# Loading the rows behind all weights, with one wait for each kind of weight, in the first stage of a two-layer transformer kernel

### What is the reference?

```python
h = layernorm(x)                                   # over the last axis, 256 wide
q = rms_norm(h @ q_a_w, q_a_ln_w) @ q_b_w           # q_b_w: (192, 32 * 192)
ckv = h @ kv_a_w
kv = rms_norm(ckv[..., :64], kv_a_ln_w) @ kv_b_w    # kv_b_w: (64, 32 * 256)
...                                                # rope, causal softmax
x = x + out @ o_w                                  # o_w: (32 * 128, 256)
```

### What was edited?

The waits for a chunk are split by kind of weight: TensorE waits for the query weights before it turns them, for the key and value weights before it turns those, and for the output weights before it multiplies. The load of the rows is issued after the last chunk of the second trip. VectorE takes the statistics of the rows in the last group, after that group's copies and before its splits, and normalizes after the splits.

```diff
--- before.py
+++ after.py
@@ -104,7 +104,8 @@
         ps_q = [psum(f"ps_q{u}") for u in range(G)]
         ps_kv = [psum(f"ps_kv{u}") for u in range(G)]
 
-        raw_loaded, x_loaded = [sems(f"raw_loaded{n}") for n in range(U // L)], sems("x_loaded")
+        q_loaded, kv_loaded, o_loaded = ([sems(f"{t}_loaded{n}") for n in range(U // L)] for t in ("q", "kv", "o"))
+        x_loaded = sems("x_loaded")
         q_ready = sems("q_ready")
         kv_ready = sems("kv_ready")
         q_turned = sems("q_turned")
@@ -132,13 +133,12 @@
                     if i:
                         sp.wait_ge(lo_done, U * (i - 1) + L * (n + 1))
                     q1, q2, kv = (t[n][:].rearrange("p l h n -> p (l h n)") for t in (raw_q1, raw_q2, raw_kv))
-                    sp.dma_start(q1, wq_dram[i, n, 0:P]).then_inc(raw_loaded[n], 16)
-                    sp.dma_start(q2[0:64], wq_dram[i, n, P:QLR]).then_inc(raw_loaded[n], 16)
-                    sp.dma_start(q2[64:P], wq_dram[i, n, P:QLR]).then_inc(raw_loaded[n], 16)
-                    sp.dma_start(kv, kvb_dram[i, n]).then_inc(raw_loaded[n], 16)
-                    sp.dma_start(raw_o[n][:].rearrange("p l h n -> p (l h) n"), o_dram[i, n]).then_inc(raw_loaded[n], 16)
-                if i == 0:
-                    sp.dma_start(x_res[:], hbm["L0_attn_hidden_states"].rearrange("b (j p) d -> p (b j) d", p=P)).then_inc(x_loaded, 16)
+                    sp.dma_start(q1, wq_dram[i, n, 0:P]).then_inc(q_loaded[n], 16)
+                    sp.dma_start(q2[0:64], wq_dram[i, n, P:QLR]).then_inc(q_loaded[n], 16)
+                    sp.dma_start(q2[64:P], wq_dram[i, n, P:QLR]).then_inc(q_loaded[n], 16)
+                    sp.dma_start(kv, kvb_dram[i, n]).then_inc(kv_loaded[n], 16)
+                    sp.dma_start(raw_o[n][:].rearrange("p l h n -> p (l h) n"), o_dram[i, n]).then_inc(o_loaded[n], 16)
+            sp.dma_start(x_res[:], hbm["L0_attn_hidden_states"].rearrange("b (j p) d -> p (b j) d", p=P)).then_inc(x_loaded, 16)
             following.load(sp, hbm)
             sp.wait_ge(x_loaded, 16)
 
@@ -152,11 +152,11 @@
         @block.tensor
         def _(pe):
             for base in range(0, NH // 2, G):
-                loads = 80 * (base // U + 1)
+                trip = base // U + 1
                 for u in range(G):
                     n, m = (base + u) % U // L, u % L
                     if m == 0:
-                        pe.wait_ge(raw_loaded[n], loads)
+                        pe.wait_ge(q_loaded[n], 48 * trip)
                     if base:
                         pe.wait_ge(lo_done, base - G + u + 1)
                     for h in range(2):
@@ -165,6 +165,8 @@
                     last.then_inc(q_ready, 1)
                 for u in range(G):
                     n, m = (base + u) % U // L, u % L
+                    if m == 0:
+                        pe.wait_ge(kv_loaded[n], 16 * trip)
                     for h in range(2):
                         for part in range(2):
                             last = nc.tensor.transpose(ps_kv[u][:, 128 * h + 64 * part:128 * h + 64 * part + 64],
@@ -172,6 +174,8 @@
                     last.then_inc(kv_ready, 1)
                 for u in range(G):
                     n, m = (base + u) % U // L, u % L
+                    if m == 0:
+                        pe.wait_ge(o_loaded[n], 16 * trip)
                     pe.wait_ge(q_turned, base + u + 1)
                     pe.wait_ge(kv_turned, base + u + 1)
                     for h in range(2):
@@ -224,7 +228,7 @@
                     dve.wait_ge(kv_ready, base + u + 1)
                     nc.vector.tensor_copy(kv_t[u][:].rearrange("p h r n -> p (h r n)"), ps_kv[u][:, 0:256]).then_inc(kv_turned, 1)
                 if base == NH // 2 - G:
-                    layer_norm()
+                    statistics()
                 for u in range(G):
                     n, m, c = (base + u) % U // L, u % L, (base + u) % U
                     dve.wait_ge(hi_done, base + u + 1)
@@ -234,8 +238,8 @@
                     split(w1lo[:, i, c, :, 64:128], raw_q1[n][:, m, :, DN:DN + DR], w1hi[:, i, c, :, 64:128])
                     split(w2lo[:, i, c, :, 64:128], raw_q2[n][:, m, :, DN:DN + DR], w2hi[:, i, c, :, 64:128])
                     split(volo[:, i, c, :], ps_q[u][:, 0:D], vohi[:, i, c, :]).then_inc(lo_done, 1)
-                if base == NH // 2 - 2 * G:
-                    statistics()
+                if base == NH // 2 - G:
+                    layer_norm()
 
 
 def start_constants(nc, sems, ident, mask, exponent):
```

### What did one profiled run look like?

One profiled execution on the slowest core, in us unless ns is written; L12 is line 12 of the kernel. 1 busy time (PEld: TensorE's weight loads), 2 busy tenths in 40 slices (PEclk: granted clock), 3 DMA queues, 4 the chain that ended last, 5 costly groups with the idle time before them and its releaser, 6 DMA issues. The chain is left out here.

```text
span 2244.2 us, 47973 instructions
## 1 busy us (share of the span) xinstructions
PE 2015.1 (90%) x13206; PEld 1620.7 (72%) x13207; DVE 1466.3 (65%) x4547; ACT 1232.1 (55%) x3635; POOL 1002.0 (45%) x1526
## 2 busy tenths in 40 slices
PE   6869999999999999969699999999999995399992
PEld 5658887888888788857577778777787775367771
DVE  2766676666666676649577777777777767733335
ACT  3446666666666666644366666666666663233330
POOL 0124444444343444434355555555555551166661
PEclk9689999999999999999899999999999996599996
DMA  9140000000000000016600100100010005132225
GB/s 252 52 144 1 0 14 21 0 0 14 21 0 0 23 12 0 0 60 195 204 20 16 38 14 16 37 16 19 14 35 19 16 8 190 59 94 87 89 87 208
DMA packets 77780, 117.48 MB, mean 52 GB/s; under 512 B 13025, under 2 KB 57442, under 8 KB 77090
## 3 DMA queue, kind: packets, MB, share of 16 engines
q1 hardware_dynamic: 65794, 91.98, 13.4%
q0 software_dynamic: 7584, 20.72, 3.0%
q10 hardware_dynamic: 4352, 4.20, 0.6%
HBM read 78.73 MB, written 38.14 MB: 52 GB/s over the span
## 5 line engine op out<-in xcount | busy, mean ns | idle before, releaser
L680 POOL TENSOR_SCALAR la_probs<-la_probs,la_inverse 128x512 f32<-128x512 f32 (+3 forms) x512 | 262.9, 532 | 407.3 <-DVE la_inverse L981 407.3
L680 POOL TENSOR_SCALAR ga_probs<-ga_probs,ga_inverse 128x512 f32<-128x512 f32 (+3 forms) x512 | 263.0, 533 | 255.1 <-DVE ga_inverse L981 253.1
L973 DVE CUSTOM_DVE_ANT_0 la_probs<-la_ps_s,mask 128x512 f32<-128x512 f32 (+3 forms) x512 | 240.5, 489 | 200.1 <-PE la_ps_s L745 187.0
L973 DVE CUSTOM_DVE_ANT_0 ga_probs<-ga_ps_s,mask 128x512 f32<-128x512 f32 (+3 forms) x512 | 235.6, 483 | 150.6 <-PE ga_ps_s L745 149.3
L876 ACT ACTIVATE ga_probs<-ga_probs,ga_neg_max 128x512 f32<-128x512 f32 (+3 forms) x512 | 285.1, 557 | 60.9 <-DVE ga_neg_max L973 60.9
L876 ACT ACTIVATE la_probs<-la_probs,la_neg_max 128x512 f32<-128x512 f32 (+3 forms) x512 | 286.2, 559 | 28.9 <-DVE la_neg_max L973 28.8
L745 PE MATMUL la_ps_s<-la_keys,la_qt_hi 128*128 128x512 f32 (+3 forms) x1024 | 257.5, 339 | 6.5 <-DMA la_keys<-scratch_lk 4.9
L760 PE MATMUL ga_ps_t<-ident,ga_probs 128*128 128x128 f32 x1280 | 206.3, 276 | 1.5 <-ACT ga_probs_t L885 0.5
L760 PE MATMUL la_ps_t<-ident,la_probs 128*128 128x128 f32 x1280 | 202.7, 273 | 1.7 <-POOL la_probs L680 0.8
L667 POOL TENSOR_TENSOR ga_q_tok<-ga_rot_a,ga_rot_b 128x512 f32<-128x512 f32 x128 | 163.9, 1280 | 87.3 <-DVE ga_rot_b L956 87.3
L745 PE MATMUL ga_ps_s<-ga_keys,ga_qt_hi 128*128 128x512 f32 (+3 forms) x512 | 178.5, 361 | 16.3 <-DVE ga_neg_max L973 16.2
(11 more groups left out here) (315 smaller groups left out, 5198.2 us busy)
## 6 DMA issues: line engine op xcount, KB each, us to landing
ga_keys<-scratch_fk SPq DMA_DIRECT2D x32, 256.0 KB, 2.6
w_lo<-in_L_ffn_w SPq DMA_DIRECT2D x8, 1024.0 KB, 11.2
w_lo<-scratch_expert_rows SPq DMA_DIRECT2D x3, 2048.0 KB, 12.6
lw_raw_o<-in_L_attn_o_w SPq DMA_DIRECT2D x8, 512.0 KB, 11.6
x_res<-in_L_attn_hidden_states SPq DMA_DIRECT2D x2, 2048.0 KB, 20.9
ga_values<-scratch_fv SPq DMA_DIRECT2D x32, 128.0 KB, 2.0
lw_raw_q<-in_L_attn_q_b_w SPq DMA_DIRECT2D x8, 384.0 KB, 6.3
lw_raw_q<-in_L_attn_q_b_w SPq DMA_DIRECT2D x16, 192.0 KB, 7.0
```

The costliest lines, as they stand in the source:

```text
L680: last = nc.gpsimd.tensor_scalar(pr, pr, inverse[k % P_RING][:, c:c + 1], 1.0, ALU.mult, ALU.mult)
L973: nc.vector.tensor_tensor_reduce(out=probs[k % P_RING][:, P_OFF[q]:P_OFF[q] + nk], in0=ps_s[(3 * k + n) % 2][:, col:col + nk], in1=mask[:, ...
```

### What were the times without the change?

| quantity | value |
|---|---|
| median of three runs | 2243.46 us |
| the profiled execution, its own time | 2246.81 us |
| its span | 2244.2 us |
| mean granted TensorE clock | 0.945 |
| TensorE matmul busy | 2015.1 us, 90% |
| VectorE busy | 1466.3 us, 65% |
| ScalarE busy | 1232.1 us, 55% |
| GpSimd busy | 1002.0 us, 45% |
| HBM read, written | 78.73 MB, 38.14 MB |

### Faster or slower?

New time over old: 0.9962, so close to no change.

The changed kernel took 2237.72 us (median of 12 runs, 2234.85 to 2242.79), beside 2244.89 us for the kernel before (median of 12, 2235.49 to 2253.35). The ratio is 0.9962 with a 95% interval of 0.9948 to 0.9977: 8.5 us of 2243.46 us (0.38%; the two medians as they stand are 7.2 us apart), faster beyond the interval of the measurement and, by the point estimate, inside 0.5%. The fastest runs of the two kernels are nearly equal (2234.85 and 2235.49 us); what went is the long runs.

A forecast was written before the change was run, and what follows sets the result against it. Loads until 50 us, then VectorE's statistics, were taken to bound the first stage; after the change, the rows and VectorE's work behind them. Saving 12.3 us less 3.5 us nets 8.8 us: 2243.5 to 2234.7 us, range 2229 to 2240.

The forecast's parts named there:

- the finer waits: First stage, TensorE's waits for weights: each group's transposes start earlier, by about 3 us in the first group.
- the wait and the clock: Third group: TensorE's 4.31 us wait for weights goes and its clock should stay up to the end of the groups.
- the rows as the new limit: First stage: TensorE through at about 60 us, the rows land at about 60.5 us and become the path.
- The chain behind them: VectorE after the rows land: 6.5 us of statistics, then about 10 us of splits and normalization, in series.
- 3.5 us for a cold start: Next stage: TensorE, idle about 17 us before it, starts cold; two or three steps with 1.5 us more each.
- the forecast of 8.8 us: Whole kernel: net gain, 12.3 us saved in the first stage less 3.5 us given back; 2243.5 to 2234.7 us.

### Why was the prediction right, and where it was off?

Eight traces of seven kernels (of the kernel with the finer waits alone, two). The third group is counted from its first transpose to the last group's first, and the last column from there to the start of the next stage:

| kernel | TensorE's wait in the third group, us | clock after it | third group, us | next stage starts, us | ratio | last group and the rest, us |
|---|---|---|---|---|---|---|
| before | 4.31 | 0.50 | 21.00 | 89.34 | | 23.82 |
| changed | 0.90 | 1.00 | 10.74 | 78.68 | 0.9962 | 26.25 |
| changed, one wait per chunk | 0.90 | 1.00 | 10.74 | 81.10 | 0.9964 | 25.91 |
| changed, rows back in the middle | 3.03 | 0.52 | 19.18 | 81.14 | 0.9974 | 21.34 |
| before with finer waits | 1.54 and 4.16 | 1.00 and 0.52 | 11.27 and 20.38 | 76.15 and 86.04 | 0.9981, 0.9979 | 23.84 and 23.83 |
| before with the statistics moved | 2.65 | 0.53 | 18.48 | 84.82 | 0.9983 | 21.73 |
| before with spare transposes in the wait | filled | 1.00 | 13.92 | 81.10 | 0.9983 | 23.82 |

**The main cause.** With the rows loaded behind the weights, TensorE no longer waits for weights in the third group and keeps its clock there: the group takes 10.74 us instead of 21.00. Those 10.26 us are the main part of the 10.66 us by which the next stage starts earlier. The group also begins 2.83 us earlier, by the finer waits, and the last group with what stands behind it takes 2.43 us longer, as VectorE now waits for the rows. Most of the 10.26 us is the clock: with the wait of the kernel before filled by spare transposes and nothing else changed, the rest of the group took 8.58 us instead of 15.61, and the next stage started at 81.10 instead of 89.34 us.

**What each part is worth.** With the rows alone put back in the middle of the changed kernel, the third group took 19.18 us and the last group with the rest 21.34. So the rows' place gains 8.44 us in the third group and costs 4.91 us behind it, and as the group begins 1.07 us later in the changed kernel, 2.46 us are left at the next stage. The move of the statistics lets the last group's products run: with the rows in the middle, the last column is 21.34 and 21.73 us with it and 23.82 to 23.84 without, 2.1 to 2.5 us. All of this is read from single traces. In time the parts are not separated: the interval of the ratio is 0.9948 to 0.9977 for the changed kernel and 0.9959 to 0.9989 with the rows back in the middle, and it holds 1 for the statistics moved alone (0.9965 to 1.0001) and for the spare transposes (0.9964 to 1.0002). The load of the rows moved alone was not run.

**What the rows' place does to the times.** In the five traces with the rows in the middle and the wait left as it is, the wait is 1.54 to 4.31 us, and the third group runs at half clock in four of them. The single times are wider there: before 2238.03 to 2255.75 us (31 runs), finer waits alone 2235.59 to 2248.18, the changed kernel with the rows back in the middle 2237.74 to 2247.31, but 2234.85 to 2242.79 for the changed kernel and 2238.09 to 2244.53 for it without the finer waits. At the fast end the kernels are alike. That the spread in time comes from this clock is read from two traces of one kernel (1.54 us and 1.00: 76.15 us; 4.16 us and 0.52: 86.04 us); for every timed run it is not shown.

**Right: the wait and the clock.** The prediction said that the wait for weights would go and the clock stay up to the end of the groups. It went (0.90 us for VectorE remained), and the clock was 1.00 to 63.24 us, where TensorE was through; 60 us had been forecast. The Trainium skill, "TensorE: Matmul & The Clock Gate", section "What's actually happening", says that "the default state is throttled, and activity releases the throttle"; the spare transposes agree with it as far as keeping the clock goes, since activity alone kept 1.00 where the kernel before had 0.50. That activity also brings the clock back took long here: in the kernel before, TensorE worked without a stop for about 18 us behind that wait before 1.00 returned.

**Right: the finer waits.** They were to bring the first group forward by about 3 us. The second chunk was begun at 14.56 instead of 17.49 us, 2.93 us. In the changed kernel they are worth 2.42 us at the next stage.

**Right in kind, 1.8 us off: the rows as the new limit.** They were to land at about 60.5 us, on the ground that the queue would stay nearly full. It did not: its share over the first 64 us fell from 95.5% to 89.9%, and the rows landed at 62.33 us. The chain behind them was forecast as 16.5 us and took 16.35. So the next stage started at 78.68 us, forecast 77; 10.66 us saved, forecast 12.3.

**Wrong: 3.5 us for a cold start.** The prediction held that TensorE, idle before the next stage, would need some 18 us to get its clock back, as after 49.91 us, and took this as two or three steps of 1.5 us each, a price for which it named no row. TensorE idled 15.45 us and was back at 1.00 within 7.3 us of the stage's first matmul; before, with 2.74 us of idle and a start at 0.51 as well, within 6.1. TensorE's first matmul of that stage and the first of its fifth block of projections, which waits for VectorE, before:

```profile
89.34 1.08 PE L363 MATMUL li_ps_x<-ident,x_res 128*128 128x128 f32 x4 [2.74 <-PEq L84]
...
105.73 0.38 PE L373 MATMUL li_ps_p<-li_wa_hi,li_xt_hi 128*128 128x320 f32 x1 [0.48 <-DVE li_kv L458]
```

and the second of them after, where the first stands at 78.68 us:

```profile
95.21 0.39 PE L377 MATMUL li_ps_p<-li_wa_hi,li_xt_hi 128*128 128x320 f32 x1 [0.49 <-DVE li_kv L462]
```

From the one to the other it takes 16.39 us before and 16.53 after. Up to there the cold start costs 0.14 us: the clock was away only 1.2 us longer than before, and at this point TensorE waits for VectorE in both kernels.

**Not foreseen: loss further on.** The attention's first matmul comes at 134.30 us before and 124.97 after, 9.33 us earlier, and the end of the span 6.5 us earlier. From the input stage's first matmul to the attention's it is 44.96 us before and 46.29 after. The 1.33 us lie late in that stage, where VectorE waits 1.81 us for the transfer of `li_t_lo` to `scratch_lk` after and 0.36 us before. In the eight traces, three took 46.3 to 46.5 us, with 1.73 to 1.81 us of this wait and the clock back 7 to 8 us after the stage's first matmul (the changed kernel, the same with one wait per chunk, and one of the two with the finer waits alone). Four took 44.4 to 45.3 us, with 0.33 to 0.42 us of this wait and the clock back after 5 to 6 us. The kernel with the spare transposes fits neither group: 45.85 us, and no such wait. So a later return of the clock may cost up to 1.3 us by the end of that stage; which follows from which was not isolated. From the attention to the end of the span it is 2109.9 to 2112.7 us, least before and most after; whether these 2.8 us are more than variation between executions, eight traces can't say.

So the forecast of 8.8 us came out close to the measured 8.5 us by luck in part. Between the two traces, whose spans differ by 6.5 us, the stage saved 1.6 us less than forecast, the cold start cost 0.14 to 1.33 us and not 3.5, and 2.8 us behind the attention's first matmul had not been counted. The 8.5 us come from the timed runs of both kernels and not from this pair.

### What carries over to other kernels?

Look at a large load that nobody needs yet where it stands between two loads that TensorE waits for: the wait itself was 4.31 us here, and the half clock behind it cost 7.0 us more. When a kernel's times spread and its fastest runs stay the same under a change, look for a wait of variable length beside a clock level, and profile the same kernel twice before a mechanism is read from one trace. And when the load is put last, add up what follows it in series: here 16.35 us on VectorE, which took back 4.91 of the 8.44 us that the rows' place had won in the third group.

### What did the runs show of the hardware?

- The clock came back at very different distances. After the wait in the third group TensorE worked without a stop and stayed at 0.50 for about 18 us, in four traces (in the kernel before from 49.91 to 67.7 us). In the next stage it was back within 5.1 to 8.1 us of the first matmul, in all eight. The operations of the two stages differ; which property of them matters was not tried.
- The length of a wait alone didn't tell whether the clock would fall. Waits of 0.90 and 1.54 us in the third group left it at 1.00, as did 2.46 us ahead of the last group in the changed kernel without the finer waits. But shorter waits ahead of the last group were followed by 0.50: 1.84 us in one trace with the finer waits alone and 2.01 us in that with the spare transposes. Waits of 2.65, 3.03, 4.16 and 4.31 us in the third group were followed by 0.50 too.
- The clock need not fall during the wait. Before, it fell at about 47.5 us, with TensorE idle until 49.91; behind the waits of 1.84, 2.01, 2.65, 3.03 and 4.16 us it fell 0.5 to 1.6 us after TensorE had gone back to work.
- The records show a granted clock of 1.00 from 17.49 to 36.70 us in the kernel before, but a transpose takes 0.42 us there, as in the stretch at 0.50, and 0.27 us once it is fast. At the start of a span the length of a matmul says more than the recorded clock.
